# A two-block transformer on one core: the second block's first norm loads and the sends of block 12 reordered

### What is the reference?

```python
def _modulate(h, shift, scale):
    return h * (1.0 + scale[:, None, :]) + shift[:, None, :]
...
h = _modulate(_ln(x), sh_msa, sc_msa)
qkv = (h @ w_qkv + b_qkv).reshape(B, N, 3, nh, hd).transpose(2, 0, 3, 1, 4)
...
x = x + g_msa[:, None, :] * o
xn = _modulate(_ln(x), sh_mlp, sc_mlp)
gate_logits = xf @ w_gate
topk_logits, topk_idx = jax.lax.top_k(gate_logits, TOP_K)
...
return x + g_mlp[:, None, :] * moe
```

### What does the change do?

In attention 1, SyncE no longer waits for the dense MLP's gates and loads the attention gates of blocks 0 and 1 ahead of step 0, but at the end of its step 0, behind the load of shift and scale of block 1. And block 12 loses its place among the blocks whose rows are sent at the end of the step in which they are ready (step 18); it is now sent in step 19, where block 11 is sent as well, behind the root of block 15 and ahead of that step's `landed`.

```diff
@@ scattered(s, late)
-                    if b >= NB - 4 and b == b0:
+                    if b > NB - 4 and b == b0:
                         step, at_end = ready, True
                     else:
                         step, at_end = ready + 1 + (b - b0 if b < NB - 4 else 0), False
@@ sync(sp) of attention
                 if l:
                     mod_load(sp, modf_bc, mod_f[l], 0, modf_in)
-                    sp.wait_ge(z_gate[0], TOKENS // P)
-                    for b in range(2):
-                        gate_load(sp, l, b)
                 else:
                     load_ada1(sp)
@@ body(s) of sync
                     if b is not None and b + 1 < NB:
                         sp.wait_ge(ln_x, 2 * L + 2 * b + 2)
                         mod_load(sp, moda_bc, mod_a[l], b + 1, moda_in)
+                    if l and s == 0:
+                        sp.wait_ge(z_gate[0], TOKENS // P)
+                        for b in range(2):
+                            gate_load(sp, l, b)
                     if l == 0:
                         start_more(s)
```

### What did one profiled run look like?

One profiled execution on the slowest core, in us unless ns is written; L12 is line 12 of the kernel. 1 busy time (PEld: TensorE's weight loads), 2 busy tenths in 40 slices (PEclk: granted clock), 3 DMA queues, 4 the chain that ended last, 5 costly groups with the idle time before them and its releaser, 6 DMA issues.

```text
span 1632.3 us, 37897 instructions
## 1 busy us (share of the span) xinstructions
PE 1535.9 (94%) x15125; PEld 1409.4 (86%) x15125; DVE 1037.2 (64%) x2568; ACT 696.2 (43%) x1688; POOL 392.4 (24%) x429
## 2 busy tenths in 40 slices
PE   7999999995999998799999999559999999999997
PEld 4799999984888887799999998459999999988987
DVE  4377877775666777477788786555555555555454
ACT  4455666653443343466656564122233233322221
POOL 1111111111001102111233323422333333323333
PEclk9899999995999999899999998669999999999999
DMA  7245777776467672212344234458899998897892
GB/s 241 49 128 137 186 189 194 188 188 180 126 211 243 212 237 78 59 50 72 102 119 118 80 99 157 162 215 268 302 299 331 317 290 299 287 313 232 268 348 43
DMA packets 136162, 310.76 MB, mean 190 GB/s; under 512 B 21562, under 2 KB 95529, under 8 KB 130226
## 3 DMA queue, kind: packets, MB, share of 16 engines
q1 hardware_dynamic: 119474, 278.48, 53.7%
q0 software_dynamic: 16512, 29.86, 7.9%
HBM read 233.14 MB, written 80.30 MB: 192 GB/s over the span
## 4 chain that ended last, share of the span: by engine, by line
PE 88%; DVE 3%; DMA 3%; issue 2%; ACT 2%; SPq 1%; POOL 1%; POOLq 0%; DVEq 0%; ACTq 0%
PE scores L318 23%; PE gemm L318 17%; PE probT_ps L1842 13%; PE gemm L1842 9%; PE scores L1242 6%; PE tbank L1321 4%; PE tbank L318 3%; PE probT_ps L1267 3%; PE tbank L1814 2%; PE probT_ps L1343 1%; PE probT_ps L1221 1%; PE tbank L424 1%; DMA rows<-htok,pos 1%; PE tbank L1221 1%; POOL rows L750 1%
## 5 line engine op out<-in xcount | busy, mean ns | idle before, releaser
L318 PE MATMUL scores<-hs,up 128*128 128x512 f32 (+3 forms) x1890 | 424.0, 364 | 3.3 <-DVE hs L1707 3.3
L318 PEld LDWEIGHTS scores<-hs,up 128*128 128x128 f32 (+1 forms) x1890 | 315.5, 190 | 47.6 <-DVE hs L1707 4.3
L1772 DVE CAST gelu_hi<-gel 128x512 fp32r<-128x512 f32 (+1 forms) x270 | 110.6, 410 | 307.8 <-ACT gel L1691 304.5
L1691 ACT ACTIVATE gel<-scores,bup 128x512 f32<-128x512 f32 (+1 forms) x198 | 119.0, 601 | 377.9 <-PE scores L318 377.9
L318 PE MATMUL gemm<-hs,wqk 128*128 128x256 f32 (+1 forms) x1792 | 252.5, 293 | 5.6 <-ACT qkT L868 2.9
L318 PEld LDWEIGHTS gemm<-hs,wqk 128*128 128x128 f32 (+1 forms) x1792 | 231.0, 196 | 10.2 <-ACT qkT L868 4.0
L1842 PE MATMUL probT_ps<-dn,gelu_hi 128*128 128x288 f32 x1080 | 231.1, 303 | 0.0
L1842 PEld LDWEIGHTS probT_ps<-dn,gelu_hi 128*128 128x128 f32 x1080 | 178.3, 190 | 14.5 <-issue 3.2
L1774 DVE TENSOR_TENSOR gelu_lo<-gel,gelu_hi 128x512 fp32r<-128x512 f32 (+1 forms) x270 | 166.0, 615 | 9.3
L1842 PE MATMUL probT_ps<-dn,gelu_lo 128*128 128x288 f32 x540 | 159.2, 295 | 0.0
L1842 PE MATMUL gemm<-dn,gelu_hi 128*128 128x288 f32 x756 | 156.2, 295 | 0.0
(11 more groups left out here) (204 smaller groups left out, 2453.8 us busy)
## 6 DMA issues: line engine op xcount, KB each, us to landing
dn<-dn_d SPq DMA_DIRECT2D x22, 2736.0 KB, 13.4
up<-up_d SPq DMA_DIRECT2D x22, 2304.0 KB, 11.7
rows<-blank SPq DMA_DIRECT2D x37, 588.0 KB, 8.6
moda_bc<-mod_a SPq DMA_DIRECT2D x64, 288.0 KB
modf_bc<-mod_f SPq DMA_DIRECT2D x64, 288.0 KB, 7.2
up<-upt_d SPq DMA_DIRECT2D x22, 432.0 KB, 12.4
gate_bc<-gate_a SPq DMA_DIRECT2D x64, 144.0 KB
up_d<-up SPq DMA_DIRECT2D x8, 1152.0 KB, 5.6
```

The lines of the kernel that those rows point to most:

```text
L318: mm = pe.matmul(dst, stationary(a, rows), moving(b, rows), start=(n == 0), stop=(n == len(PAIRS) - 1))
L1691: act.activation(gel[n % 3][:, cols], up_ps[n % 2][:, cols], ACT.Gelu_apprx_tanh, bias=bias[:, m:m + 1]).then_inc(gelu_sb[l], 1)
L1772: dve.tensor_copy(gelu_hi[n % 3][:, cols], gel[n % 3][:, cols]).then_inc(g_hi[l], 1)
```

### How fast was the old version?

| | |
|---|---|
| time, median of three runs | 1621.09 us (1619.72 to 1621.95) |
| span of the profiled execution | 1632.3 us (its own time 1634.05 us) |
| granted TensorE clock, mean | 0.951 |
| PE busy | 1535.9 us (94%) |
| DVE busy | 1037.2 us (64%) |
| PE's share of the chain that ended last | 88% |
| from one send's start to the next, 1070.28 to 1071.54 us | 1.26 us |
| last send issued, its data landed | 1076.60, 1079.16 us |
| PE resumes in the expert MLP | 1082.21 us |

### Faster or slower?

Change in run time: -0.46%.

The changed kernel takes 1613.59 us (median of 5, 1610.15 to 1623.04) against 1621.09 us (median of 5, 1618.85 to 1621.95): ratio 0.9954, 95% interval 0.9933 to 0.9975, so 7.5 us less, between 4 and 11. Measured again, later, it took 1617.73 us against 1624.13 us, ratio 0.9960 (0.9944 to 0.9975).

What follows compares the result with a forecast made beforehand. The prediction took TensorE to bound the kernel nearly everywhere, with the change acting at two places where it idles; 5.3 + 0.7 + 3.9 = 9.9 us, a little of it lost, gave 1611.6 us, range 1608.5 to 1615.5.

Steps and rivals of the forecast that it cites:

- The idle gap at the start: Start of attention 1: block 1's shift and scale, loaded earlier, let TensorE run straight into the transposes, 5.3 us less.
- The faster clock behind the gap: Start of attention 1: TensorE may keep its faster clock once the idle gap has vanished, allowed 0.7 us.
- The end of attention 1: Block 15's root, freed from block 12's sends, and GpSimd's vanished idle 4.18 us bring the last landing 3.9 us earlier.
- The strongest way to a slower kernel: Eight sends landing near 10 us late hold block 13's sends back 7 us, start's gain lost: near 1624.5 us; slower 0.02.
- The sum: Whole kernel: 5.3 + 0.7 + 3.9 = 9.9 us less, a little of it expected to be lost.

### Why was the prediction right, and which of its terms were mis-sized?

The forecast was 1611.6 us, 1608.5 to 1615.5; measured 1613.59 us, 7.5 us less than before instead of 9.5. The main cause of the outcome is that two stretches in which TensorE stood idle became shorter. With the load of block 1's shift and scale put ahead of the wait for the dense MLP's last gate products, the way from those products to the scores of step 2 took 12.2 to 12.4 us in three traces, against 18.9 to 20.0 us in four without it. With block 12's sends put behind block 15's root, the end of attention 1 (from block 10's last send to the last landing) took 47.3 to 48.0 us in three traces, against 50.4 to 51.1 us in the four in which block 15's root still waited for block 12's sends to land. By means that is 7.1 and 3.1 us.

- **The idle gap at the start, forecast 5.3 us: right.** TensorE had waited 5.33 us and VectorE 6.92 us for a load issued only behind the wait and four gate loads. Now the load is issued at 640.71, its data are there when VectorE wants them at 649.80, and TensorE goes from the products into the transposes. With the load put ahead of the gate loads but behind the wait, 2.37 us of TensorE's idle time were left: the four gate loads ahead of it had cost 2.96 us, the wait the rest.
- **The faster clock behind the gap, forecast 0.7 us: right in kind, too small.** From the transposes to the scores it took 6.76 us before (667.17 to 673.93) and 5.13 us after (652.76 to 657.89): 1.6 us. The granted clock fell within the gap, was 0.50 from 667.17 to 671.00 us, and rose again before the scores; after, it was 1.00 all the way. The 28 products alone went from 5.10 to 3.84 us of busy time. The 0.7 us was an allowance that no row had priced.
- **The end of attention 1, forecast 3.9 us: mechanism right, size too large.** Block 15's norm came 4.9 us earlier behind the root's input, as forecast, and GpSimd's idle time ahead of block 14's sends went. But it measured 3.3 us between the two traces, and 3.1 us by the means. The idle 4.18 us ahead of block 14's sends, which the forecast counted in full, held 0.3 us of issue that every send has: block 14's first send stood 5.13 us behind block 13's last, where 1.26 us is the usual distance, so 3.87 us could go. And block 13's first send came 0.5 us later behind the root's input (13.80 us against 13.27), not 0.2 us. 3.87 less 0.53 is the 3.34 us by which block 14's first send came earlier.
- **What pays at the end is the root's time, not the sends' new place:** with block 12's sends left where they were and only the root's wait for their landing dropped, the end took 47.83 us.
- **The strongest way to a slower kernel did not come.** Behind eight sends in a row the last had landed 2.8 us after its issue (1036.18 to 1039.01), behind four 2.6 us (1055.34 to 1057.94), and no later wait took the start's gain: the scores of the next step came 18.26 us behind, 18.25 us before.
- **The sum, forecast 9.9 us:** the traces give 7.1 + 3.1 = 10.2 us, the clocked medians 7.5 us (4 to 11) and, repeated, 6.4 us (4.1 to 9.1). That the traces come so near to 9.9 is partly luck: the clock's term was 0.9 us too small and the end's 0.6 to 0.8 us too large. The two parts alone give 4.4 us (0 to 8.8) and 3.6 us (-0.3 to 7.5) by their ratios, 8.0 us together, so they add up within what can be measured. That about 3 us of the sum don't show in the medians stays open. The fastest executions lie further apart, 8.7 us (1618.85 and 1610.15) and, repeated, 10.7 us (1622.34 and 1611.61), so that a loss of 3 us is not shown either. In the stretches where no effect of the change is seen, the one ahead of both places moved between 645.5 and 654.6 us from trace to trace and the middle of attention 1 between 351 and 356 us; a lower clock somewhere that gives back 3 us on average would not be seen under that in one trace of each kernel.

### What carries over to other kernels?

On a queue that issues in program order, look at what a wait holds back that doesn't need it: here the wait for, and the loads of, gates not wanted for three steps held back the load that the next norm wanted at once. Price such a gap with the slower clock that was seen behind it (1.6 us behind 5.33 us of idleness here), not by its idle time alone. When an engine both computes and issues sends, put the one small computation on which others wait ahead of the sends and their landing; and where spans differ from run to run by more than the effect, judge by the stretch between two fixed events in several traces.

### What did the runs show of the hardware that I had not expected?

From issue to landing, equal sends took very different times. The last send of block 10 took 10.00 us from issue to landing before, and 10.06 us after; the 2736 KB weight load `dn` was issued in SyncE's queue 1.3 us ahead of it (1027.30 us), and landed 12.1 us later. In all eight traces block 10's last send took 10.0 to 10.4 us. The last sends of blocks 11 and 15, with no such load beside them, took 2.50 to 2.56 us in these two traces, 2.49 to 2.97 us in the others. The chain of waits of after shows both:

```profile
1009.08 10.06 DMA rows<-htok,pos
...
1053.84 2.52 DMA rows<-htok,pos
```

The Trainium skill ("DMA: Bandwidth & Descriptors", Anatomy of one DMA — SWDGE (gpsimd) path) gives, for a DMA from GpSimd, a fixed 2.0 us and bytes at 436 GB/s; for one send of 128 rows of 294 floats (150,528 bytes) that makes an estimate of 2.35 us. The unhindered sends here, at 2.5 us, agree nearly. That the weight load is the cause of the 10 us is argued from the overlap and was not tried. Block 12's last send lies between: before, the root that waited for its landing ran 3.9 us behind its issue (1046.65 to 1050.56).

The spread between executions also surprised: 1621.25 to 1637.36 us for 35 executions of the kernel before on one chip. The longer ones had the lower mean granted clock (correlation -0.89 over the 35): 0.960 at 1621.25 us, 0.949 at 1637.36 us.
